# Recurrence stage: both batches transposed at once into two banks, the added identity made by GpSimd, output products with a wait each

## Chip, cores and metric

The kernel runs on the 8 cores of one Trainium2 chip. Each core works on its own 2 of 16 sequences and none waits for another. The metric is the device time of the slowest core in microseconds; lower is better.

## What is computed

A small language-model tower over 16 sequences of 512 tokens with 64 features: an embedding from six tables with a layer norm, a bidirectional recurrence, a product-key memory with causal attention, windowed attention, and a mixture of 8 experts. The change lies in the recurrence:

```python
Bu_r = einsum('blh,ph->blp', x, B_bar_r); Bu_i = einsum('blh,ph->blp', x, B_bar_i)
xs = associative_scan(binop, (Lambda, Bu))            # complex state, 64 per direction, along the sequence
ys = einsum('blp,hp->blh', xs_r, C_real) - einsum('blp,hp->blh', xs_i, C_imag)
y  = gelu(ys + D * x)                                 # one for each direction, the second on x flipped
h  = h + y_forward + flip(y_backward)                 # x is the layer norm of h
```

The rotation of the complex state is taken out of the scan: the inputs are turned by cosine and sine tables, added, scanned with a real decay, and turned back.

## The kernel before

One program, in stages with a barrier of all engines between them (`front`, `ssm_layer`, `memory_turns`, `window_attention`, `experts`). Within a stage each engine has its own hand-written instruction list, and semaphores order them. A stage's sequences are `g` = 0 and 1 (`B` = 2 on a core), of 512 tokens, `TT` = 4 tiles of 128.

`front` ends with a row of filler matmuls on TensorE (`fill(16, 1)`, L426), which is the last work of that stage on any engine. `ssm_layer` (L624 to 787) then runs for the two batches:

- TensorE: waits for `pair_ready`; one `warm_up` (a 128x128 product of the identity that nobody reads, L80); `transposes(0, 0)`: four transposes of `normal` into `bank[0]` (L660); three warm-ups; a wait for `xs_ready`, since the same bank is to be reused; `transposes(1, 1)`; `inputs(0, 0)` and `inputs(1, 1)`: four products each into banks 1 to 4 (L670), for direction 1 first; then for each batch `outputs` (six products into `bank[5 + j % 2]`, direction 0 in partitions 0 to 63 and direction 1 in 64 to 127, L682), `add_directions` (four products with `pair`, which adds both halves, L691) and warm-ups.
- ScalarE: rounds the weights of the memory's heads (`round_heads`, L719 and L720), copies the transposed inputs to `xs` (L712), rounds the other half, rounds half of a table (L727), then Gelu for each batch (L730) and a square root.
- GpSimd: expands `w2` (L739), subtracts the rounded from the raw table (L743), does the same for the heads' weights (two operations, L748), and then, for each batch, sums the two parts of direction 1 (L751).
- VectorE: clears the lower half of `xs` (L758), makes `pair` = left + right half of the identity (L759), and for each batch: four parts (bank times cosine or sine table, L766), the sum of direction 0 (L769), the scans of direction 0 and 1 (L771, L774), and four backs (state times table, L779). Then it adds the result to `h` (L782) and normalises.

The four backs of a batch are in the order direction 0 cosine, direction 0 sine, direction 1 cosine, direction 1 sine. An fp32 product of 512 columns shows as two matmul records.

Of the kernel before, what the change touches and what calls it, by code (L numbers as in the profile page):

```python
# [12 lines left out]
ALU = mybir.AluOpType  # L13
ACT = mybir.ActivationFunctionType
AX = mybir.AxisListType

P = 128
CORES = 8
BATCH, S, D = 16, 512, 64
B = BATCH // CORES  # L20
TT = S // P
# [55 lines left out]
def warm_up(nc, k, n, out=7):  # L77

    for _ in range(n):
        nc.tensor.matmul(k["bank"][out][:, 0:P], k["ident"][:], k["ident"][:], start=True, stop=True)  # L80
# [543 lines left out]
def ssm_layer(nc, io, k):  # L624
# [3 lines left out]


    bank, h, ssm = k["bank"], k["h"], k["ssm"]  # L630
    with ExitStack() as c:
        def sb(name, shape, dt=F32):
            return c.enter_context(nc.sbuf_tensor(f"s_{name}", shape, dt))
# [4 lines left out]
        xs = sb("xs", [P, B, S])  # L638
        part = sb("part", [P, 2, 2, S])
        turned = sb("turned", [P, 2, S])  # L640
# [3 lines left out]
        pair = sb("pair", [P, D])  # L644
# [10 lines left out]
        @block.tensor  # L655
        def _(pe):
            def transposes(g, j):

                for t in range(TT):
                    last = nc.tensor.transpose(bank[0][0:D, t * P:(t + 1) * P], k["normal"][:, g * TT + t, :], k["ident"][:])  # L660
                last.then_inc(turned_t, 1)

            def inputs(g, j):

                pe.wait_ge(blank, 1)
                pe.wait_ge(xs_ready, g + 1)
                for d in (1, 0):
                    for half in range(2):
                        pe.wait_ge(u_used, g * 4 + 2 * (1 - d) + half + 1)
                        nc.tensor.matmul(bank[1 + 2 * d + half][:], ssm["inw"][:, d, half, :], xs[:, j, :],  # L670
                                         start=True, stop=True).then_inc(u_ready, 1)

            def outputs(g, j):

                o = bank[5 + j % 2]
                for n in (2, 0, 1):
                    for d in range(2):
                        if n == 0:
                            pe.wait_ge(backed, 4 * g + 2 * d + 2)
                        w = (ssm["outw"][:, d, 0, :], ssm["outw"][:, d, 1, :], ssm["skip"][:, d, :])[n]  # L680
                        x = (back[:, j % 2, d, 0, :], back[:, j % 2, d, 1, :], xs[:, j, :])[n]
                        last = nc.tensor.matmul(o[d * D:(d + 1) * D, :], w, x, start=(n == 2), stop=(n == 1))  # L682
                last.then_inc(y_ready, 1)

            def add_directions(g, j):

                pe.wait_ge(y_used, g + 1)
                if g:
                    pe.wait_ge(sum_used, g)
                for t in range(TT):  # L690
                    last = nc.tensor.matmul(bank[7][:, t * D:(t + 1) * D], both[:, j % 2, t * P:(t + 1) * P], pair[:],  # L691
                                            start=True, stop=True)
                last.then_inc(sum_ready, 1)

            pe.wait_ge(pair_ready, 1)
            warm_up(nc, k, 1)
            transposes(0, 0)
            warm_up(nc, k, 3)
            pe.wait_ge(xs_ready, 1)
            transposes(1, 1)  # L700
            inputs(0, 0)
            inputs(1, 1)
            for g in range(B):
                outputs(g, g)
                add_directions(g, g)
                warm_up(nc, k, 6 if g == 0 else 10, out=0)

        @block.scalar
        def _(act):
            def copy(g, j):  # L710
                act.wait_ge(turned_t, g + 1)
                nc.scalar.activation(xs[0:D, j, :], bank[0][0:D, :], ACT.Copy).then_inc(xs_ready, 1)  # L712

            mem = k["mem"]

            def round_heads(half):

                rows = slice(half * D, (half + 1) * D)
                nc.scalar.activation(mem["keyhigh"][rows], ssm["keyw"][:], ACT.Copy).then_inc(highs, 1)  # L719
                nc.scalar.activation(mem["wqhigh"][rows], ssm["wq"][:], ACT.Copy).then_inc(highs, 1)  # L720

            round_heads(0)
            copy(0, 0)
            copy(1, 1)
            round_heads(1)
            raw, high, _ = half_table(mem, 1)
            nc.scalar.activation(high, raw, ACT.Copy).then_inc(highs, 1)  # L727
            for g in range(B):
                act.wait_ge(y_ready, g + 1)
                nc.scalar.activation(both[:, g % 2, :], bank[5 + g % 2][:], ACT.Gelu).then_inc(y_used, 1)  # L730
            for g in range(B):
                deviate(nc, k, act, MEMORY, g)

        @block.gpsimd
        def _(pool):
            ch = Chain(pool, weights)
            tail = k["tail"]
            pool.wait_ge(tail["loaded"], TAIL_LOADS * 16)
            ch.add(nc.gpsimd.tensor_tensor(tail["w2"][:], bcast(ssm["w2in"][:].unsqueeze(2), [P, EXPERTS // 2, 2, D]),  # L739
                                           bcast(tail["vmask"][:].unsqueeze(1).unsqueeze(3), [P, EXPERTS // 2, 2, D]), ALU.mult))  # L740
            mem = k["mem"]
            raw, high, low = half_table(mem, 0)
            ch.add(nc.gpsimd.tensor_tensor(low, raw, high.bitcast(F32), ALU.subtract))  # L743
            pool.wait_ge(highs, 2)
            ch.wait()
            for low, raw, high in ((mem["keylow"][0:D], ssm["keyw"][:], mem["keyhigh"][0:D]),
                                   (mem["wqlow"][0:D], ssm["wq"][:], mem["wqhigh"][0:D])):
                ch.link(nc.gpsimd.tensor_tensor(low, raw, high.bitcast(F32), ALU.subtract))  # L748
            for g in range(B):
                pool.wait_ge(u_used, 4 * (g + 1) + 2)  # L750
                nc.gpsimd.tensor_tensor(turned[:, 1, :], part[:, 1, 0, :], part[:, 1, 1, :], ALU.add).then_inc(sums, 1)  # L751

        @block.vector
        def _(e):
            V = nc.vector
            ch = Chain(e, dve)
            e.sem_inc(u_used, 4)
            V.memset(xs[D:P], 0.0).then_inc(blank, 1)  # L758
            V.tensor_tensor(pair[:], k["ident"][:, 0:D], k["ident"][:, D:P], ALU.add).then_inc(pair_ready, 1)  # L759
            for g in range(B):  # L760
                for d in (1, 0):
                    for half, table in enumerate(("cos", "sin")):
                        e.wait_ge(u_ready, 4 * g + 2 * (1 - d) + half + 1)
                        if g and d and half == 0:
                            e.wait_ge(sums, g)
                        V.tensor_tensor(part[:, d, half, :], bank[1 + 2 * d + half][:], along(table, d),  # L766
                                        ALU.mult).then_inc(u_used, 1)
                e.wait_ge(u_used, 4 * g + 8)
                V.tensor_tensor(turned[:, 0, :], part[:, 0, 0, :], part[:, 0, 1, :], ALU.add).then_inc(turned_v, 1)  # L769
                e.wait_ge(turned_v, g + 1)  # L770
                V.tensor_tensor_scan(state[:, g, 0, :], bcast(ssm["decay"][:, 0:1], [P, S]), turned[:, 0, :], 0.0,  # L771
                                     ALU.mult, ALU.add).then_inc(scanned, 1)
                e.wait_ge(sums, g + 1)
                V.tensor_tensor_scan(state[:, g, 1, ::-1], bcast(ssm["decay"][:, 1:2], [P, S]), turned[:, 1, ::-1], 0.0,  # L774
                                     ALU.mult, ALU.add).then_inc(scanned, 1)
                for d in range(2):
                    e.wait_ge(scanned, 2 * g + d + 1)
                    for half, table in enumerate(("cos", "sin")):
                        V.tensor_tensor(back[:, g, d, half, :], state[:, g, d, :], along(table, d), ALU.mult).then_inc(backed, 1)  # L779
            for g in range(B):  # L780
                e.wait_ge(sum_ready, g + 1)
                V.tensor_tensor(h[:, g * TT:(g + 1) * TT, :], h[:, g * TT:(g + 1) * TT, :],  # L782
                                bank[7][:, 0:TT * D].rearrange("p (t d) -> p t d", t=TT), ALU.add).then_inc(sum_used, 1)
                e.wait_ge(sum_used, g + 1)
                measure(nc, k, ch, g, k["normal"])
            for g in range(B):
                ch.add(normalise(nc, k, e, ch, MEMORY, g, k["normal"]))
# [1333 lines left out]
```

## Time and profile before

| | us |
|---|---|
| median of the runs shown | 823.71 (823.56 to 823.85) |
| the profiled run | 823.61 |
| its longest span (core 7) | 821.8 |
| shortest span (core 1) | 813.3 |
| TensorE busy on core 7 | 770.1 (94%) |
| VectorE busy | 706.4 (86%) |
| ScalarE busy | 662.9 (81%) |
| GpSimd busy | 600.0 (73%) |

The recurrence stage lies between about 38.9 and 72.1 us on core 7, a 25th part of the span; most of the rest is the memory stage. A timeline row gives the start and the duration in us, the engine (PE is TensorE's matmuls, PEld its weight loads, DVE VectorE, ACT ScalarE, POOL GpSimd), the line, what is written from what, and how many instructions the row merges; in brackets stands how long the engine had been idle and whose work ended that. Ends of matmuls are modelled.

### The profile page before, as it was taken

What the parts mean: (1) busy time and instruction counts of PE and PEld (TensorE: products, weight loads), DVE (VectorE), ACT (ScalarE), POOL (GpSimd) and SP (SyncE); (2) the same over time, 40 slices, a digit from 0 to 9 for tenths busy, and PEclk for the clock granted to TensorE, in tenths of its full rate; (3) what the DMA queues carried; (4) which work ended last, traced back from release to release, by engine and by line L of the source; (5) the groups of instructions that cost most, each with busy time, mean ns of one, the idle gap of its engine ahead of it and who ended that gap; (6) DMA issues with size and microseconds to landing.
All of it is one profiled execution on the core that took longest, in us unless ns stands there. A gap on an engine that the chain in (4) does not pass through costs nothing. (4 is left out here: it accounts for less than half of the span.)

```text
span 821.8 us, 14471 instructions; the slowest of 8 cores (813.3 to 821.8 us)
## 1 busy us (share of the span) xinstructions
PE 770.1 (94%) x4192; PEld 536.3 (65%) x4192; DVE 706.4 (86%) x2019; ACT 662.9 (81%) x1348; POOL 600.0 (73%) x696
## 2 busy tenths in 40 slices
PE   7687789999999999999999999999999999998886
PEld 6646546666676767666767676767676767676565
DVE  6777589999999999989999999999999997755546
ACT  7522589999898999988989999989899999975541
POOL 1540698888797888887888888888888888873510
PEclk9998799999999999999999999999999999999989
DMA  8200000020002000200020002000200000000000
GB/s 223 93 0 2 1 0 1 1 86 19 1 2 95 9 1 2 103 2 0 2 102 2 2 1 103 1 1 2 102 2 1 2 1 1 1 0 1 2 1 14
DMA packets 4520, 20.23 MB, mean 25 GB/s; under 512 B 2207, under 2 KB 2790, under 8 KB 3386
## 3 DMA queue, kind: packets, MB, share of 16 engines
q1 hardware_dynamic: 4442, 19.30, 7.1%
q8 instruction: 35, 0.57, 0.3%
q14 instruction: 43, 0.35, 0.1%
HBM read 19.04 MB, written 0.26 MB: 23 GB/s over the span
## 5 line engine op out<-in xcount | busy, mean ns | idle before, releaser
L979 POOL TENSOR_TENSOR k_wlow<-k_w,k_whigh 128x512 fp32r<-128x512 f32 x384 | 494.3, 1309 | 85.4 <-ACT k_whigh L1256 85.3
L1445 DVE SCALAR_TENSOR_TENSOR k_w<-bank,k_ew 128x512 f32<-128x512 f32 x512 | 345.6, 680 | 23.6 <-PE bank L1065 14.6
L1252 ACT ACTIVATE k_ew<-bank 128x512 f32<-128x512 f32 x512 | 298.6, 596 | 9.3 <-PE bank L1034 7.2
L1256 ACT ACTIVATE k_whigh<-k_w 128x512 fp32r<-128x512 f32 x384 | 242.4, 631 | 45.0 <-DVE k_w L1445 42.4
L1057 PE MATMUL bank<-k_whigh,k_thigh 128*128 128x512 f32 x384 | 216.2, 563 | 4.0 <-ACT k_kvs L1268 3.6
L1034 PE MATMUL bank<-k_pieces,k_sel 128*128 128x512 f16 x512 | 198.4, 389 | 9.7 <-DVE k_w L1445 8.5
L1065 PE MATMUL bank<-k_wlow,k_thigh 128*128 128x512 f32 x384 | 154.9, 403 | 0.2 <-POOL k_wlow L979 0.2
L1062 PE MATMUL bank<-k_whigh,k_tlow 128*128 128x512 f32 x384 | 154.2, 402 | 0.0
L1060 PE MATMUL bank<-k_w,k_table 128*128 128x512 f32 x256 | 133.3, 602 | 0.0
L1034 PEld LDWEIGHTS bank<-k_pieces,k_sel 128*128 128x128 f16 x512 | 53.9, 106 | 95.1 <-issue 45.1
L1057 PEld LDWEIGHTS bank<-k_whigh,k_thigh 128*128 128x128 f32 x384 | 75.0, 195 | 26.2 <-issue 16.2
L1065 PEld LDWEIGHTS bank<-k_wlow,k_thigh 128*128 128x128 f32 x384 | 72.6, 189 | 16.8 <-POOL k_wlow L979 0.7
L1062 PEld LDWEIGHTS bank<-k_whigh,k_tlow 128*128 128x128 f32 x384 | 73.5, 191 | 9.6
L1146 PEld LDWEIGHTS bank<-k_vp,k_pt 128*128 128x128 f32 x300 | 53.3, 189 | 20.4 <-issue 14.3
L1364 DVE TENSOR_TENSOR k_tlow<-k_table,k_thigh 128x384 fp32r<-128x384 f32 x56 | 57.1, 1019 | 0.0
L1358 DVE CAST k_thigh<-k_table 128x384 fp32r<-128x384 f32 x56 | 52.1, 931 | 1.3 <-DMA k_table<-in_table 1.2
L1146 PE MATMUL bank<-k_vp,k_pt 128*128 128x64 f32 x300 | 47.9, 249 | 0.0
L1060 PEld LDWEIGHTS bank<-k_w,k_table 128*128 128x128 f32 x256 | 45.8, 194 | 2.2
L1245 ACT ACTIVATE k_pieces<-bank 128x1024 f16<-128x1024 f16 x32 | 32.7, 1023 | 2.0 <-PE bank L1024 2.0
L1470 DVE TENSOR_REDUCE k_peak<-bank 128x1 f32<-128x128 f32 (+3 forms) x64 | 30.8, 483 | 2.3 <-PE bank L1118 2.2
L1283 ACT ACTIVATE k_pr<-bank,k_peak 128x128 f32<-128x128 f32 (+3 forms) x60 | 32.0, 533 | 0.0
L1099 PEld LDWEIGHTS bank<-k_wo,k_kvs 128*128 128x128 f32 x128 | 22.4, 190 | 13.1 <-DVE k_ks L1457 9.6
(302 smaller groups left out, 1127.5 us busy)
## 6 DMA issues: line engine op xcount, KB each, us to landing
k_table<-in_table SPq DMA_DIRECT2D x8, 2048.0 KB, 9.1
k_sel<-in_pair_sel SPq DMA_DIRECT2D x1, 512.0 KB
wtab<-in_w_tables SPq DMA_DIRECT2D x1, 288.0 KB, 3.0
bxcx<-in_ssm_bc SPq DMA_DIRECT2D x1, 256.0 KB, 3.1
wk<-in_wq_pk_keys SPq DMA_DIRECT2D x1, 256.0 KB, 5.8
out<-h SPq DMA_DIRECT2D x2, 128.0 KB, 2.0
e_w<-in_w SPq DMA_DIRECT2D x1, 130.0 KB
wq<-in_wq SPq DMA_DIRECT2D x1, 128.0 KB
```

The lines of the kernel that those rows point to most:

```text
L979: G.tensor_tensor(wlow[:, r, :], wt[:, r, :], whigh[:, r, :].bitcast(F32), ALU.subtract).then_inc(s["wlow"], 1)
L1034: T.matmul(Z[jp % 4][:], sel[:, jp // (JT // 4) % 2, jp % (JT // 4), :], pieces[:, n % 2, jp // (JT // 4), :], start=True, stop=True).then ...
L1057: T.matmul(KV[:], thigh[:, hd % 2, at, :], whigh[:, r, :], start=first, stop=False)
L1060: T.matmul(KV[:], table[:, hd % 2, jp, :], wt[:, r, :], start=first, stop=end).then_inc(s["product"], 1)
L1062: T.matmul(KV[:], tlow[:, hd % 2, at, :], whigh[:, r, :], start=False, stop=False)
L1065: T.matmul(KV[:], thigh[:, hd % 2, at, :], wlow[:, r, :], start=False, stop=end).then_inc(s["product"], 1)
L1146: last = T.matmul(to[:, 0:D], turned[:, x * P:(x + 1) * P], vp[:, x, :], start=(x == 0), stop=(x == it))
L1252: A.activation(ew[:, g % 4, :], Z[g % 4][:], ACT.Exp).then_inc(s["exp"], 1)
L1256: A.activation(whigh[:, g % RING, :], wt[:, g % RING, :], ACT.Copy).then_inc(s["whigh"], 1)
L1358: V.tensor_copy(high, raw).then_inc(s["thigh"], 1)
L1364: V.tensor_tensor(low, raw, high.bitcast(F32), ALU.subtract).then_inc(s["tlow"], 1)
L1445: V.scalar_tensor_tensor(wt[:, g % RING, :], Z[g % 4][:], -SHIFT, ew[:, g % 4, :], ALU.is_ge, ALU.mult).then_inc(s["weight"], 1)
```

## The change

- `bank[0]` and `bank[6]` take the transposed inputs of batch 0 and 1, so neither set of transposes waits; both come first in TensorE's list, and all warm-ups of the head (8 instead of 4) behind them.
- `pair` is made by GpSimd, as its first instruction of the stage, and TensorE waits for it only ahead of `add_directions(0, 0)`.
- ScalarE copies both inputs first and rounds the heads' weights afterwards.
- GpSimd's sum of batch 0 stands ahead of the two subtractions for the heads, instead of behind them, and it waits for that sum's end.
- The output products run direction by direction, each behind a wait for its own back; before, the first product of each direction waited for both of that direction's backs.

```diff
+    XT = (bank[0], bank[6])
...
-                    last = nc.tensor.transpose(bank[0][0:D, t * P:(t + 1) * P], k["normal"][:, g * TT + t, :], k["ident"][:])
+                    last = nc.tensor.transpose(XT[j][0:D, t * P:(t + 1) * P], k["normal"][:, g * TT + t, :], k["ident"][:])
...
-                for n in (2, 0, 1):
-                    for d in range(2):
-                        if n == 0:
-                            pe.wait_ge(backed, 4 * g + 2 * d + 2)
-                        w = (ssm["outw"][:, d, 0, :], ssm["outw"][:, d, 1, :], ssm["skip"][:, d, :])[n]
-                        x = (back[:, j % 2, d, 0, :], back[:, j % 2, d, 1, :], xs[:, j, :])[n]
-                        last = nc.tensor.matmul(o[d * D:(d + 1) * D, :], w, x, start=(n == 2), stop=(n == 1))
+                for d in range(2):
+                    nc.tensor.matmul(o[d * D:(d + 1) * D, :], ssm["skip"][:, d, :], xs[:, j, :], start=True, stop=False)
+                for d in range(2):
+                    for half in range(2):
+                        pe.wait_ge(backed, 4 * g + 2 * d + half + 1)
+                        last = nc.tensor.matmul(o[d * D:(d + 1) * D, :], ssm["outw"][:, d, half, :], back[:, j % 2, d, half, :],
+                                                start=False, stop=(half == 1))
...
                 if g:
                     pe.wait_ge(sum_used, g)
+                else:
+                    pe.wait_ge(pair_ready, 1)
...
-            pe.wait_ge(pair_ready, 1)
-            warm_up(nc, k, 1)
-            transposes(0, 0)
-            warm_up(nc, k, 3)
-            pe.wait_ge(xs_ready, 1)
-            transposes(1, 1)
+            for g in range(B):
+                transposes(g, g)
+            warm_up(nc, k, 8)
...
-                nc.scalar.activation(xs[0:D, j, :], bank[0][0:D, :], ACT.Copy).then_inc(xs_ready, 1)
+                nc.scalar.activation(xs[0:D, j, :], XT[j][0:D, :], ACT.Copy).then_inc(xs_ready, 1)
...
-            round_heads(0)
-            copy(0, 0)
-            copy(1, 1)
-            round_heads(1)
+            for g in range(B):
+                copy(g, g)
+            for half in range(2):
+                round_heads(half)
...
             ch = Chain(pool, weights)
+            nc.gpsimd.tensor_tensor(pair[:], k["ident"][:, 0:D], k["ident"][:, D:P], ALU.add).then_inc(pair_ready, 1)
...
+            pool.wait_ge(u_used, 4 + 2)
+            nc.gpsimd.tensor_tensor(turned[:, 1, :], part[:, 1, 0, :], part[:, 1, 1, :], ALU.add).then_inc(sums, 1)
+            pool.wait_ge(sums, 1)
             pool.wait_ge(highs, 2)
...
-            for g in range(B):
+            for g in range(1, B):
                 pool.wait_ge(u_used, 4 * (g + 1) + 2)
...
-            V.tensor_tensor(pair[:], k["ident"][:, 0:D], k["ident"][:, D:P], ALU.add).then_inc(pair_ready, 1)
```

## Rows read from the trace of the kernel before

**Rows 1.** Table of cores: span, mean granted TensorE clock.

```profile
core 5: 814.5 us, clock 0.983
...
core 7: 821.8 us, clock 0.975
```

**Rows 2.** TensorE, core 7, timeline: start, duration, line, operation, count.

```profile
37.25 1.39 PE L399 MATMUL bank<-ones 128*128 128x128 f32 x11
43.47 0.49 PE L80 MATMUL bank<-ident 128*128 128x128 f32 x2 [4.83 <-DVE s_pair L759]
...
46.67 7.36 PE L670 MATMUL bank<-s_xs,ssm_inw 128*128 128x512 f32 x16
```

**Rows 3.** Timeline of VectorE, core 7, 35 to 85 us.

```profile
39.27 0.91 DVE L758 MEMSET s_xs<- 64x1024 f32 x1 [3.54 <-PEq L210]
40.21 3.21 DVE L759 TENSOR_TENSOR s_pair<-ident 128x64 f32<-128x64 f32 x1
48.05 0.69 DVE L766 TENSOR_TENSOR s_part<-bank,ssm_cos 128x512 f32<-128x512 f32 x1 [4.64 <-PE bank L670]
48.91 0.69 DVE L766 TENSOR_TENSOR s_part<-bank,ssm_sin 128x512 f32<-128x512 f32 x1 [0.17 <-PE bank L670]
...
51.35 0.69 DVE L769 TENSOR_TENSOR s_turned<-s_part 128x512 f32<-128x512 f32 x1
52.08 1.22 DVE L771 TENSOR_TENSOR_SCAN s_state<-ssm_decay,s_turned 128x512 f32<-128x512 f32 x1
...
55.52 0.69 DVE L779 TENSOR_TENSOR s_back<-s_state,ssm_cos 128x512 f32<-128x512 f32 x1
56.12 0.69 DVE L779 TENSOR_TENSOR s_back<-s_state,ssm_sin 128x512 f32<-128x512 f32 x1
```

**Rows 4.** Timeline of GpSimd, core 7, 35 to 85 us.

```profile
38.92 1.04 POOL L739 TENSOR_TENSOR e_w<-e_w2in,w_vmask 128x512 f32<-128x512 f32 x1 [8.04 <-SPq L631]
39.92 3.42 POOL L743 TENSOR_TENSOR k_tlow<-k_table,k_thigh 128x1536 fp32r<-128x1536 f32 x1
43.48 2.34 POOL L748 TENSOR_TENSOR k_keylow<-keyw,k_keyhigh 64x1024 fp32r<-64x1024 f32 x1
45.90 1.26 POOL L748 TENSOR_TENSOR k_wqlow<-wq,k_wqhigh 64x512 fp32r<-64x512 f32 x1
49.75 1.28 POOL L751 TENSOR_TENSOR s_turned<-s_part 128x512 f32<-128x512 f32 x1 [2.59 <-DVE s_part L766]
```

**Rows 5.** Timeline of all engines, core 7, from 25 us: both engines at once.

```profile
27.52 2.34 POOL L473 TENSOR_TENSOR ssm_sin<-outer 128x1024 f32<-128x1024 f32 x1
27.59 2.30 DVE L511 TENSOR_SCALAR n_var<-n_mean_var 128x4 f32<-128x4 f32 x1
...
31.80 0.17 DVE L511 TENSOR_SCALAR n_var<-n_mean_var 128x4 f32<-128x4 f32 x1
```

**Rows 6.** Timeline of ScalarE, core 7, 35 to 85 us.

```profile
44.78 0.59 ACT L712 ACTIVATE s_xs<-bank 64x512 f32<-64x512 f32 x1 [4.29 <-PE bank L660]
...
58.83 0.60 ACT L730 ACTIVATE s_both<-bank 128x512 f32<-128x512 f32 x1 [6.92 <-PE bank L682]
```

**Rows 7.** Busy time by stretch, core 7; then granted clock, DMA share, GB/s.

```profile
37.00:38.70 1.70, 1.64 (x14) 1.45 (x13) 0.00 (x0) 0.00 (x0) 0.00 (x0) 0.98 0.00 0
44.00:47.00 3.00, 3.00 (x15) 2.78 (x14) 0.00 (x0) 0.68 (x2) 2.92 (x2) 0.50 0.00 0
```

**Rows 8.** Timelines of TensorE, core 7 and core 5, where the next stage starts.

```profile
72.12 1.03 PE L1152 MATMUL bank<-ident,normal 128*64 128x128 f32 x8 [1.37 <-PEq L631]
...
71.52 1.04 PE L1152 MATMUL bank<-ident,normal 128*64 128x128 f32 x8 [1.37 <-PEq L631]
```

**Rows 9.** Costliest groups, in the page: busy, mean ns, idle before.

```profile
L1445 DVE SCALAR_TENSOR_TENSOR k_w<-bank,k_ew 128x512 f32<-128x512 f32 x512 | 345.6, 680 | 23.6 <-PE bank L1065 14.6
```

**Rows 10.** Timeline of TensorE's weight loads, core 7, 56.8 to 58.9 us.

```profile
56.86 0.20 PEld L682 LDWEIGHTS bank<-s_back,ssm_outw 128*64 128x64 f32 x4 [1.01 <-DVE s_back L779]
...
57.77 0.14 PEld L682 LDWEIGHTS bank<-s_back,ssm_outw 128*64 128x64 f32 x1 [0.29 <-issue]
```

## The prediction

> **What bounds the kernel now.** I read first the table of cores [rows 1]. The slowest core, 7, has a span of 821.8 us; the program took 823.61 us in the profiled run, so 1.8 us lie around the span, and the median of the runs shown, 823.71, is 0.1 above it. Every sum below starts from 823.61. The page's chain of waits covers only the end of the program, so for a stage at 39 to 72 us I went by the timelines of the engines, one after another: the reader is to see which engine starts last after each hand-over.
>
> TensorE ends its fill at 37.25 + 1.39 = 38.64 and then does nothing until 43.47, because its first wait is for the added identity [rows 2]. VectorE clears `xs` from 39.27 to 40.18 and then spends 3.21 us on the addition of two 128x64 halves, 40.21 to 43.42 [rows 3]. The reason stands in GpSimd's rows: its subtraction of the table runs 39.92 to 43.34 [rows 4], and the small addition ends 0.08 us after it. The same is seen earlier, where both engines meet: a TENSOR_SCALAR over four columns takes 2.30 us beside a GpSimd operation that ends at 29.86, and 0.17 us with GpSimd idle [rows 5]. So VectorE stands still while GpSimd has an operation running, in some forms of instruction at least. From 43.47 on the order is a chain: transposes, copy, input products (46.67), VectorE's parts (48.05, 48.91), sum of the parts (51.35), scans, backs, outputs, Gelu, added directions, normalisation, and the next stage at 72.12 [rows 2, 3, 6, 8]. VectorE has no gap inside it that the input side could fill, so what the first part gains is carried to the end of the stage unless VectorE is held again.
>
> **The change, part by part.** *The head.* The new transposes wait for nothing. GpSimd and VectorE start the stage at 38.92 and 39.27, 0.28 and 0.63 us after TensorE's fill has ended [rows 3, 4]; I let TensorE start at 38.96, near the first of them. It does eight transposes in 1.03 us in the next stage [rows 8], so here they end at 39.99. The first four are done by 39.6, ScalarE's copies take 0.59 each [rows 6], and `xs` is there for batch 0 at 40.2, when the clearing (40.18) is done too. Eight warm-ups are 16 records; the fill's 11 records took 1.39 us with the last one's tail, 0.11 to 0.12 each [rows 2], so 16 cost 1.87 from about 39.78. The input products begin at 41.65 instead of 46.67. The granted clock is 0.98 from 37.00 to 38.70 and 0.50 from 44.00 to 47.00, after the 4.83 us without work [rows 7]; without that idle time I take the high level (2.4 GHz) for the new head. Eight products took 7.36 us, of which 0.86 each is VectorE's pace (48.91 less 48.05) [rows 2, 3]: 7 x 0.86, plus 1.02 for the last, is 7.04, so 0.32 was lost to the low clock, and the first part follows 1.38 - 0.32 = 1.06 after the first product. That gives 42.71 and 43.57 for the first two parts: **5.34 us earlier** than 48.05 and 48.91.
>
> *The addition on GpSimd.* It reads an eighth of the columns of the 1.04 us operation behind it [rows 4]; its cost lies between nothing and 1.04, I take 0.25. It moves the subtraction of the table to about 40.2 to 43.6. The new place of the sum of batch 0 is ready at 43.57 + 0.84 = 44.41 (49.75 less 48.91), so there is 0.8 us of slack, and even at the upper end of the bound the sum is late by no time. `pair` itself is next read by `add_directions`, some 15 us later. The copies now stand ahead of `round_heads` on ScalarE: the first roundings lay before between the stage's start and GpSimd's use at 43.48, 4.6 us at most [rows 4], so behind the copies (40.8) they are done by 45.4, before GpSimd asks for them at 45.8. The second bank costs nothing: bank 6 is first written by the outputs of batch 1.
>
> *What GpSimd does next, and whom it holds.* Before, the two subtractions for the heads (2.34 and 1.26 us) ran 43.48 to 47.16, while VectorE had nothing to do. Now they stand behind the sum of batch 0. The sum is ready to start 0.84 after the second part starts and takes 1.28; 0.08 to 0.14 later the first subtraction starts [rows 4], at 43.57 + 2.24 = 45.81. VectorE's own sum starts 2.44 after the second part (51.35 less 48.91), at 46.01. GpSimd is first by 0.2 us. Both inputs of VectorE's sum lie in SBUF, as they did for the slow addition. I therefore let it wait until 45.81 + 2.34 = 48.15 and end at 48.7 (between 0.08 and 0.69 after, from the slow addition and the undisturbed sum; its 512 columns are nearer to the second), instead of 46.70: **2.0 us lost**. The second subtraction, asked for at 48.23, waits in turn and runs from 48.7 to 49.96; VectorE's scan follows its sum by 0.04 and would be held from 48.74: it would end 1.1 us late. Whether a scan is held at all, no row shows; its cost is between nothing and 1.26, and I take **1.1**, because its two tensors lie in SBUF as in the rows that show holding, and the parts that read PSUM (0.68 mean beside a GpSimd that works most of the time [rows 9]) are the form that is not held. The Trainium skill ("SBUF — State Buffer", Who interferes with whom) states that a VectorE instruction with two SBUF inputs contends with a GpSimd instruction that reads SBUF, and that whichever is issued first holds the other off entirely; by it the scan is held as well and the sum is the one I take, by the elementwise rows alone it would be 1.1 us better. Behind this the two subtractions are over, and backs and parts run as before. Of the waits that GpSimd gets ahead of the subtractions (the parts, its own sum, the rounded heads), only the subtractions are queued behind, and nobody reads their results before the stage that starts at 72.12. No DMA is moved; the tail's loads, for which GpSimd waits, have landed when its first operation starts at 38.92.
>
> *The output products.* The last back of a batch ends at 56.12 + 0.69 = 56.81 and Gelu starts at 58.83 [rows 3, 6]. Between them TensorE starts four weight loads at 56.86 (two products side by side, one per half of the columns of the array) and the last load of the last product at 57.77 [rows 10]. The backs end 0.60 apart. In the new order the first product of direction 1 needs only the back that ends 0.60 earlier. If it may run beside direction 0's second product, as those two do now, the last product starts about 0.5 us sooner than now and Gelu gains 0.5 to 0.65; if the new order makes them follow each other, four products from 55.06 at 0.86 end no more than 0.1 sooner. I take **0.55**, bounds 0.1 and 0.65. Only batch 1's counts; batch 0's is hidden behind VectorE's work on batch 1.
>
> *Sum:* 5.34 - 2.0 - 1.1 + 0.55 = 2.8 us. 823.61 - 2.8 = **820.8 us**. The next stage has all its inputs long before and should start 2.8 us earlier on each core.
>
> **The rivals.** (1) *VectorE isn't held.* The sum and the scans run beside GpSimd. Against it: the 3.21 and 2.30 us [rows 3, 5]; for it: none of these rows is a 512-column sum or a scan. It gives 5.34 + 0.55 = 5.9 us: 817.7. (2) *Only the sum is held*, because the scan is of another kind or wins the race against the second subtraction: 5.34 - 2.0 + 0.55 = 3.9: 819.7. (3) *The clock falls in the new head*, and transposes and warm-ups take twice as long (1.03 + 1.87 = 2.9 us more), which leaves 2.8 - 2.9: 823.7. Against it: the eight transposes at 72.12 took 1.03 us after a pause of 1.37 us, longer than the new one [rows 8]; for it: the high level had been back only since about 37 [rows 7]. (4) *Slower than before: the stage behind pays in clock.* From its first transposes to the end core 5 needs 814.5 - 71.52 = 743.0 us, core 7 821.8 - 72.12 = 749.7 for the same work [rows 1, 8]. So one and the same program varies by 6.7 us there. If an earlier start moves the slowest core to a worse course by more than 2.8 us, the change is lost; at half of that spread the time is 824.2, at the whole 827.5; I name 825. Against it: both runs before agree within 0.3 us.
>
> **How the numbers follow.** Chances: forecast 0.45, (1) 0.15, (2) 0.14, (3) 0.10, (4) 0.10, and 0.06 for a luckier course of the clock, below 817. The range from 817.2 to 824.0 takes in the forecast with its bounds (a tail worth 0.1, 821.3; a sum that ends early), (1), (2) and (3), and leaves out 0.16. About 2% (16 us) is what a measurement of this kernel can tell from no change. The whole stage from 38.6 to 72.1 is 33.5 us long and at most 6 of them are in play, so faster by over 2% has 0.01, slower by over 2% has 0.01, and within 2% 0.98.
>
> **What the changed profile would show.** The first transposes near 39.0 and the first part near 42.7, if TensorE's head is right; the granted clock near 1.0 from 39 to 48. VectorE's sum of batch 0 with a duration near 2.7 us, and the first scan near 2.3, if GpSimd holds them; 0.69 and 1.22, if not. The small addition on GpSimd under 1 us. From the last back to Gelu about 1.5 us instead of 2.02. The next stage near 69.3 on core 7. The prediction is wrong if GpSimd's sum starts late (the race then goes to VectorE), or if the next stage begins early and its 749.7 us grow or shrink.

## The result and the profile after

| | before | after |
|---|---|---|
| median of all runs, us | 822.97 (24 runs) | 819.05 (25 runs) |
| ratio, fast runs, 95% interval | | 0.9953 (0.9936 to 0.997) |
| longest span, profiled run | 821.8 (core 7) | 816.1 (core 2) |
| recurrence stage, each core | 32.85 to 33.34 | 29.73 to 29.75 |
| from the next stage's first transposes to the end, each core | 743.0 to 749.7 | 743.1 to 748.5 |

The kernel is 0.47% faster, about 3.9 us (2.5 to 5.3), less than the 2% that would count as a clear step. It was forecast at 820.8 us, 2.8 us faster. "Recurrence stage" is here and below the time from the start of VectorE's clearing of `xs` to the next stage's first transposes; in the kernel before these are 39.27 [rows 3] and 72.12 [rows 8] on core 7, 32.85 us. In most of the kernels below it agrees on all eight cores to some hundredths of a microsecond (in the kernel before and in `e4_onlyout` three cores need 0.5 to 0.8 us more, all of it ahead of the first part), while whole runs differ by several; so the stage's length is what tells the kernels below apart. The last line of the table is the same for both kernels within the spread of their cores: behind the stage no gain or loss can be seen in these two profiles, though a spread of 6 us could hide one of a microsecond. The moment at which the stage starts varies too (35.3 to 38.8 us in the run after, 36.3 to 39.3 before), so the forecast's absolute times for the profile after (39.0, 42.7, 69.3) are to be compared as distances from the start of the stage. The ratio leaves disturbed executions out; the medians hold all.

The timeline of TensorE after, on core 2, answers to [rows 2] and the first of [rows 8]:

```profile
37.54 1.04 PE L661 MATMUL bank<-ident,normal 128*64 128x128 f32 x8 [0.30 <-PEq L210]
38.41 1.95 PE L80 MATMUL bank<-ident 128*128 128x128 f32 x16
40.20 7.03 PE L671 MATMUL bank<-s_xs,ssm_inw 128*128 128x512 f32 x16
...
51.09 4.35 PE L682 MATMUL bank<-s_back,ssm_outw 128*64 128x512 f32 x8 [2.85 <-DVE s_back L782]
...
67.61 1.03 PE L1155 MATMUL bank<-ident,normal 128*64 128x128 f32 x8 [1.37 <-PEq L632]
```

The pause of 4.83 us has become 0.30, and the products of 512 columns run at the high clock from the start (granted clock 1.00; 7.03 us instead of 7.36). A new pause of 2.85 us stands ahead of the outputs of batch 0. The reason is in VectorE's timeline, which answers to [rows 3]:

```profile
37.87 0.91 DVE L762 MEMSET s_xs<- 64x1024 f32 x1 [1.91 <-PEq L210]
41.26 0.69 DVE L769 TENSOR_TENSOR s_part<-bank,ssm_cos 128x512 f32<-128x512 f32 x1 [2.48 <-PE bank L671]
42.12 0.69 DVE L769 TENSOR_TENSOR s_part<-bank,ssm_sin 128x512 f32<-128x512 f32 x1 [0.17 <-PE bank L671]
...
44.56 2.57 DVE L772 TENSOR_TENSOR s_turned<-s_part 128x512 f32<-128x512 f32 x1
47.17 2.17 DVE L774 TENSOR_TENSOR_SCAN s_state<-ssm_decay,s_turned 128x512 f32<-128x512 f32 x1
49.26 1.19 DVE L777 TENSOR_TENSOR_SCAN s_state<-ssm_decay,s_turned 128x512 f32<-128x512 f32 x1
...
59.48 0.69 DVE L782 TENSOR_TENSOR s_back<-s_state,ssm_cos 128x512 f32<-128x512 f32 x1
60.09 0.69 DVE L782 TENSOR_TENSOR s_back<-s_state,ssm_sin 128x512 f32<-128x512 f32 x1
```

The first part comes 3.39 us after the clearing begins, instead of 8.78. Then the sum takes 2.57 instead of 0.69 and the scan 2.17 instead of 1.22. VectorE shows as busy in both; the duration alone gives the waiting away. Beside it GpSimd's timeline, which answers to [rows 4]:

```profile
37.52 0.32 POOL L737 TENSOR_TENSOR s_pair<-ident 128x64 f32<-128x64 f32 x1 [6.42 <-SPq L632]
...
38.80 3.44 POOL L744 TENSOR_TENSOR k_tlow<-k_table,k_thigh 128x1536 fp32r<-128x1536 f32 x1
42.89 1.27 POOL L746 TENSOR_TENSOR s_turned<-s_part 128x512 f32<-128x512 f32 x1 [0.65 <-DVE s_part L769]
44.24 2.34 POOL L752 TENSOR_TENSOR k_keylow<-keyw,k_keyhigh 64x1024 fp32r<-64x1024 f32 x1
46.66 1.59 POOL L752 TENSOR_TENSOR k_wqlow<-wq,k_wqhigh 64x512 fp32r<-64x512 f32 x1
```

The long subtraction starts 0.32 us ahead of VectorE's sum and ends at 46.58; the sum ends 0.55 later, at 47.13. The short one then runs 1.59 instead of 1.26, because it waits for the sum, and holds the scan. The addition of the identity's halves, which took VectorE 3.21 us, takes GpSimd 0.32.

Of the tail, ScalarE's timeline shows Gelu of batch 1 1.41 us after the last back (60.78), where it was 2.02 [rows 6]:

```profile
62.19 0.60 ACT L730 ACTIVATE s_both<-bank 128x512 f32<-128x512 f32 x1 [6.12 <-PE bank L682]
```

TensorE's weight loads on the same core, which answer to [rows 10]:

```profile
59.90 0.14 PEld L682 LDWEIGHTS bank<-s_back,ssm_outw 128*64 128x64 f32 x1 [0.29 <-DVE s_back L782]
60.22 0.24 PEld L682 LDWEIGHTS bank<-s_back,ssm_outw 128*64 128x64 f32 x3 [0.19 <-DVE s_back L782]
```

Each product has two loads, eight in all; two came before these, two come after. Of the three at 60.22, right behind the end of the third back (59.48 + 0.69), one is left of direction 0's second product and two belong to direction 1's first: these two products run side by side, and only direction 1's second waits for the last back.

Busy time by stretch on core 2 (as in [rows 7]: PE, PEld, DVE, ACT, POOL, then the granted clock):

```profile
40.00:48.00 8.00, 8.00 (x24) 3.25 (x22) 6.17 (x6) 5.05 (x6) 7.20 (x4) 1.00 0.00 0
48.00:51.00 3.00, 0.24 (x2) 0.00 (x0) 3.00 (x4) 0.00 (x0) 0.26 (x1) 1.00 0.00 0
51.00:54.00 3.00, 2.91 (x6) 1.17 (x7) 3.00 (x7) 0.00 (x0) 0.00 (x0) 0.56 0.00 0
```

The head keeps 2.4 GHz. After the new pause TensorE on this core is down to 1.2 GHz for most of 51 to 54 us, and the outputs of batch 0 take 4.35 us. Of the eight cores, with the same pause of 2.85 or 2.86 us, four have such a fall (4.32 to 4.67 us) and four have none (3.13 us). VectorE is busy all that time, and the stage has the same length on all eight, so the fall costs nothing.

### The profile page after: what moved, and what is told of

It reads as the page before. It is cut to its first block and busy times, and to the rows that moved or that the text cites. A ratio compares the mean times of both kernels' runs of the same rounds, so it can differ in the third digit from the quotient of the medians.

```text
span 816.1 us, 14488 instructions; the slowest of 8 cores (809.6 to 816.1 us)
## 1 busy us (share of the span) xinstructions
PE 771.0 (94%) x4200; PEld 537.7 (66%) x4200; DVE 706.0 (87%) x2018; ACT 663.1 (81%) x1348; POOL 600.8 (74%) x697
```

## The experiments

Theory: all of the gain is TensorE's earlier head and a shorter tail; VectorE gives 3 us of it back, because GpSimd's two subtractions hold its two-tensor operations. Rivals: the sum and the scan are slow for a reason of their own; the order of the outputs brings nothing by itself; the stage behind carries part of the difference. "Stage" is the median of the eight cores of the profiled run.

| kernel | stage, us | first part after | sum, first scan of batch 0 | last back to Gelu |
|---|---|---|---|---|
| before | 32.87 | 8.78 | 0.69, 1.22 | 2.02 |
| changed | 29.74 | 3.39 | 2.57, 2.17 | 1.41 |
| `e1_spread` | 27.07 | 3.39 | 0.69, 1.22 | 1.42 |
| `e2_oldout` | 30.34 | 3.39 | 2.57, 2.17 | 2.02 |
| `e3_oldsum` | 29.06 | 3.39 | 0.74, 2.17 | 1.42 |
| `e4_onlyout` | 32.27 | 8.79 | 0.69, 1.22 | 1.42 |
| `e5_onlypair` | 29.66 | 3.28 | 0.84, 2.17 | 2.02 |
| `e7_twice` | 31.83 | 3.39 | 2.57, 3.25 | 1.42 |
| `e8_memset` | 26.91 | 3.40 | 0.69, 1.22 | 1.42 |
| `e6_spread_warm2` | 25.86 | 2.13 | 0.74, 1.23 | 1.42 |

**The changed kernel again** (`a_after`), for company on one chip.

> The changed kernel once more, beside the others on the same chip. Theory (VectorE is held by GpSimd's two subtractions; all of the gain lies in the recurrence stage): from the clearing of xs to the next stage's first transposes 29.7 us on every core, 32.9 before; the time 3 to 4 us under the kernel before. Rival (the clock of the memory stage carries part of the gain): the stretch from those transposes to the end differs between the two kernels by more than the cores of one run differ among themselves (about 6 us).

Measured: 819.12 us against 823.7, ratio 0.9935 (0.9914 to 0.9955). Stage 29.74 on every core, to 0.01, and 743.0 to 748.6 us behind it, where the cores of the kernel before need 743.0 to 749.7. So the memory stage's spread is there in both, and the rival as it was worded did not come. A smaller shift is not excluded: the interval of the ratio is 3.7 to 7.1 us, and the stage accounts for 3.1.

**The subtractions moved** (`e1_spread`).

```diff
-            pool.wait_ge(sums, 1)
             pool.wait_ge(highs, 2)
             ch.wait()
-            for low, raw, high in ((mem["keylow"][0:D], ssm["keyw"][:], mem["keyhigh"][0:D]),
-                                   (mem["wqlow"][0:D], ssm["wq"][:], mem["wqhigh"][0:D])):
-                ch.link(nc.gpsimd.tensor_tensor(low, raw, high.bitcast(F32), ALU.subtract))
-            for g in range(1, B):
-                pool.wait_ge(u_used, 4 * (g + 1) + 2)
-                nc.gpsimd.tensor_tensor(turned[:, 1, :], part[:, 1, 0, :], part[:, 1, 1, :], ALU.add).then_inc(sums, 1)
+            pool.wait_ge(backed, 4)
+            ch.link(nc.gpsimd.tensor_tensor(mem["wqlow"][0:D], ssm["wq"][:], mem["wqhigh"][0:D].bitcast(F32), ALU.subtract))
+            pool.wait_ge(sums, 1)
+            pool.wait_ge(u_used, 8 + 2)
+            nc.gpsimd.tensor_tensor(turned[:, 1, :], part[:, 1, 0, :], part[:, 1, 1, :], ALU.add).then_inc(sums, 1)
+            pool.wait_ge(backed, 8)
+            ch.link(nc.gpsimd.tensor_tensor(mem["keylow"][0:D], ssm["keyw"][:], mem["keyhigh"][0:D].bitcast(F32), ALU.subtract))
```

> The changed kernel with GpSimd's two subtractions for the heads moved to where VectorE reads at most one tensor from SBUF: the short one behind the four backs of batch 0, the long one behind those of batch 1. Theory (GpSimd holds VectorE's sum and first scan): the sum of batch 0 falls from 2.57 to 0.69 us, the first scan from 2.17 to 1.22, the stage from 29.7 to 26.7 us, and the time by 3 us more, near 816. Rival (the sum and the scan are slow for another reason, such as the first use of their code or the state of the banks): both keep their durations and the stage stays at 29.7. A third outcome: the gain is lost again at the end of the stage, because the long subtraction holds VectorE's normalisation of batch 0; then the stage is between 27 and 29.

VectorE, `e1_spread`, core 1:

```profile
45.94 0.69 DVE L772 TENSOR_TENSOR s_turned<-s_part 128x512 f32<-128x512 f32 x1
46.67 1.22 DVE L774 TENSOR_TENSOR_SCAN s_state<-ssm_decay,s_turned 128x512 f32<-128x512 f32 x1
...
51.92 0.68 DVE L769 TENSOR_TENSOR s_part<-bank,ssm_sin 128x512 f32<-128x512 f32 x1
...
53.82 0.90 DVE L772 TENSOR_TENSOR s_turned<-s_part 128x512 f32<-128x512 f32 x1
...
60.91 1.02 DVE L102 TENSOR_SCALAR n_var<-n_mean_var 128x4 f32<-128x4 f32 x1
```

GpSimd, the same core:

```profile
51.57 1.26 POOL L750 TENSOR_TENSOR k_wqlow<-wq,k_wqhigh 64x512 fp32r<-64x512 f32 x1 [6.03 <-DVE s_back L782]
52.91 1.27 POOL L753 TENSOR_TENSOR s_turned<-s_part 128x512 f32<-128x512 f32 x1
59.57 2.34 POOL L755 TENSOR_TENSOR k_keylow<-keyw,k_keyhigh 64x1024 fp32r<-64x1024 f32 x1 [5.39 <-DVE s_back L782]
```

Both operations of batch 0 are back at their own durations, and the stage is 2.67 us shorter. The rival is out. VectorE's part at 51.92, which reads one of its two tensors from PSUM, takes its usual 0.68 us inside the short subtraction. My 26.7 us was too low by the arithmetic: 29.74 less 1.88 and 0.95 is 26.91; the other 0.16 is the sum of batch 1, which GpSimd's own sum holds (0.90), since the short subtraction delays that. The four-column TENSOR_SCALAR at 60.91 is held for 0.85 us, in time that VectorE had to spare; so, although 27.07 lies at the edge of the third outcome's 27 to 29, that outcome's cause cost nothing. In time: 816.9 us, ratio 0.991 (0.9881 to 0.994).

**The old order of the outputs** (`e2_oldout`), and **the new order alone** (`e4_onlyout`). The edit is the third hunk of the change, taken back in the first and made by itself in the kernel before in the second.

> The changed kernel with the old order of the output products. Theory (the new order is worth about 0.6 us, once, at batch 1): last back to Gelu 2.0 us instead of 1.41, stage 30.35 instead of 29.74. Rival (the new order is worth nothing, the shorter tail came from elsewhere): stage 29.74.

> The kernel before with nothing but the new order of the output products. Theory (a separate gain of 0.6 us behind the last back, whatever the head does): last back to Gelu 1.41 us instead of 2.02, stage 32.26 instead of 32.87. Rival (it works only together with the earlier head): no change, 32.87.

Stages of 30.34 and 32.27: the new order is worth 0.60 us in both surroundings, and Gelu's distance from the last back moves by just that (2.02 and 1.42). Single executions do not show it: `e4_onlyout` took 824.23 beside 820.63 for the kernel before. The same holds for the other kernels that ran once: `e2_oldout` took 819.17, `e3_oldsum` 820.62, `e5_onlypair` 820.08, `e7_twice` 818.60 and `e8_memset` 813.86. What is said of them rests on the stage's length, not on the time.

**GpSimd's sum back behind the subtractions** (`e3_oldsum`).

```diff
-            pool.wait_ge(u_used, 4 + 2)
-            nc.gpsimd.tensor_tensor(turned[:, 1, :], part[:, 1, 0, :], part[:, 1, 1, :], ALU.add).then_inc(sums, 1)
-            pool.wait_ge(sums, 1)
...
-            for g in range(1, B):
+            for g in range(B):
```

> The changed kernel with GpSimd's sum of batch 0 behind the two subtractions, as it was. Theory (whoever is issued first holds the other, and the subtractions cost VectorE wherever they meet its two-tensor operations): the long subtraction now starts at once behind the table's and ends about when VectorE's sum wants to start, so the sum is held only about 0.1 to 0.2 us, the first scan by the short subtraction about 1.1, and the second scan waits for GpSimd's sum, itself late: first back within 0.5 us of the changed kernel's, so the stage is 29.2 to 30.2 us. Rival (moving the sum ahead was needed for the gain): the stage grows by the 3.7 us of the two subtractions, to 32 or more.

GpSimd, core 1, whose stage starts at 39.66:

```profile
44.19 2.35 POOL L749 TENSOR_TENSOR k_keylow<-keyw,k_keyhigh 64x1024 fp32r<-64x1024 f32 x1
46.62 1.59 POOL L749 TENSOR_TENSOR k_wqlow<-wq,k_wqhigh 64x512 fp32r<-64x512 f32 x1
48.30 2.06 POOL L752 TENSOR_TENSOR s_turned<-s_part 128x512 f32<-128x512 f32 x1
```

VectorE, the same core:

```profile
46.36 0.74 DVE L769 TENSOR_TENSOR s_turned<-s_part 128x512 f32<-128x512 f32 x1
47.13 2.17 DVE L771 TENSOR_TENSOR_SCAN s_state<-ssm_decay,s_turned 128x512 f32<-128x512 f32 x1
50.39 1.22 DVE L774 TENSOR_TENSOR_SCAN s_state<-ssm_decay,s_turned 128x512 f32<-128x512 f32 x1 [1.09 <-POOL s_turned L752]
```

The long subtraction now ends at 46.54, only 0.18 us after VectorE's sum has begun; the sum loses 0.05 us, the scan is held, and GpSimd's sum in turn is held by the scan (2.06 instead of 1.27) and keeps the second scan waiting 1.09 us. All in all the stage is 0.68 us shorter than in the changed kernel: moving the sum ahead was a loss.

**Only the addition on GpSimd** (`e5_onlypair`). Two lines of the kernel before: the `pair` addition leaves VectorE's list and becomes GpSimd's first instruction. One bank and both waits of TensorE stay.

> The kernel before with nothing but the added identity made by GpSimd; one bank, the waits and every order stay. Theory (the head's gain is VectorE's addition no longer standing behind GpSimd's 3.42 us; the second bank adds little): first part about 3.9 us after the clearing of xs begins (8.78 before, 3.39 in the changed kernel). From there GpSimd's operations meet VectorE's again: sum, scan or second scan are held, and the stage is 29.5 to 30.5 us. Rival (without the second bank the transposes of batch 1 still wait and most of the 5.4 us stays lost): first part later than 6 us, stage over 31.

VectorE, core 1, where the clearing begins at 38.83:

```profile
42.11 0.69 DVE L766 TENSOR_TENSOR s_part<-bank,ssm_cos 128x512 f32<-128x512 f32 x1 [2.37 <-PE bank L670]
...
45.41 0.84 DVE L769 TENSOR_TENSOR s_turned<-s_part 128x512 f32<-128x512 f32 x1
```

The first part comes after 3.28 us (3.9 had been expected), 0.11 earlier than in the changed kernel with its two banks, and the stage is 29.66. These two lines alone shorten the stage by 3.21 us, 0.08 more than the whole change does. The two heads differ in more than the bank, though: this one has 4 warm-ups, the changed kernel 8, and they lie on TensorE's path (`e6_spread_warm2`, below).

**The long subtraction twice** (`e7_twice`) and **MEMSETs in place of the subtractions** (`e8_memset`).

```diff
             for low, raw, high in ((mem["keylow"][0:D], ssm["keyw"][:], mem["keyhigh"][0:D]),
+                                   (mem["keylow"][0:D], ssm["keyw"][:], mem["keyhigh"][0:D]),
```

```diff
-                ch.link(nc.gpsimd.tensor_tensor(low, raw, high.bitcast(F32), ALU.subtract))
+                ch.link(nc.gpsimd.memset(low.bitcast(F32), 0.0))
```

> The changed kernel with the long subtraction made twice by GpSimd, same result. Theory (each GpSimd operation holds the VectorE operation that is issued behind it, in the order of issue): sum of batch 0 held as before (2.57), first scan held by the second long subtraction, about 3.2 us instead of 2.17, second scan by the short one, about 2.3 instead of 1.19; stage 32.0 us, 2.3 more. Rival (VectorE's waiting operations are let through first after one GpSimd operation): sum 2.57, scans 2.17 and 1.19 or less, stage 29.7.

> The changed kernel with GpSimd's two subtractions for the heads replaced by a MEMSET of the same tiles, so the low parts of the heads' weights are left out of the result. Theory (what VectorE waits for is the interface through which GpSimd reads SBUF, and a MEMSET reads nothing; the Trainium skill, SBUF - State Buffer, Who interferes with whom, says so): sum 0.69, first scan 1.22, stage 26.7 us. Rival (any GpSimd operation that runs holds VectorE): sum and scan are held for as long as the two MEMSETs last.

GpSimd and VectorE in `e7_twice`, core 3:

```profile
43.48 5.09 POOL L753 TENSOR_TENSOR k_keylow<-keyw,k_keyhigh 64x1024 fp32r<-64x1024 f32 x2
48.65 2.06 POOL L753 TENSOR_TENSOR k_wqlow<-wq,k_wqhigh 64x512 fp32r<-64x512 f32 x1
```

```profile
43.80 2.57 DVE L773 TENSOR_TENSOR s_turned<-s_part 128x512 f32<-128x512 f32 x1
46.41 3.25 DVE L775 TENSOR_TENSOR_SCAN s_state<-ssm_decay,s_turned 128x512 f32<-128x512 f32 x1
49.58 2.21 DVE L778 TENSOR_TENSOR_SCAN s_state<-ssm_decay,s_turned 128x512 f32<-128x512 f32 x1
```

One GpSimd operation more holds one VectorE operation more: sum, scan and second scan, each once; the stage grows by 2.09 us (2.3 expected). Each of these subtractions waits for the end of the one before it (`ch.link`), so the next one is issued only when VectorE's operation already stands waiting. GpSimd and VectorE in `e8_memset`, core 4:

```profile
45.97 0.94 POOL L752 MEMSET k_keylow<- 64x1024 f32 x1
46.97 0.52 POOL L752 MEMSET k_wqlow<- 64x512 f32 x1
```

```profile
46.30 0.69 DVE L772 TENSOR_TENSOR s_turned<-s_part 128x512 f32<-128x512 f32 x1
47.03 1.22 DVE L774 TENSOR_TENSOR_SCAN s_state<-ssm_decay,s_turned 128x512 f32<-128x512 f32 x1
```

The sum starts in the middle of the first MEMSET and takes 0.69 us, the scan starts inside the second and takes 1.22. So it is not any work of GpSimd that holds VectorE: subtractions, which read SBUF, do, and MEMSETs, which only write it, do not. That fits what the page "SBUF — State Buffer" of the Trainium skill states (Who interferes with whom): a VectorE instruction with two SBUF inputs contends with a GpSimd instruction that reads SBUF, not with one that only writes it. The stage of 26.91 is what 29.74 less the two holds gives; the 26.7 expected had the same slip in the sum as for `e1_spread`.

**Fewer warm-ups** (`e6_spread_warm2`): `e1_spread` with `warm_up(nc, k, 2)` instead of 8, and `e1_spread` again (`e1b_spread`) beside it.

> The changed kernel with GpSimd's two subtractions moved as in e1_spread, and 2 instead of 8 warm-ups ahead of the input products. Theory (TensorE's head now sets VectorE's first part, the warm-ups are on that path, and the clock does not need them after the fill of the stage before): first part 1.3 us earlier, at 2.1 us after the clearing of xs begins instead of 3.39; about 0.2 us of it is given back, because GpSimd's subtraction of the table ends at 4.4 us and its sum of batch 0 then runs into VectorE's; stage 26.0 us instead of 27.07, granted clock 1.0 through the input products. Rival (without the warm-ups the clock falls in the input products): the parts are 1.7 us apart instead of 0.86 and the stage is 27 us or more.

> The kernel of e1_spread again, on the same chip as e6_spread_warm2: stage 27.07 us on every core, and a time about 1 us above that of e6_spread_warm2 and 6 us below the kernel before.

TensorE, `e6_spread_warm2`, core 6, where the clearing begins at 38.64:

```profile
38.31 1.03 PE L661 MATMUL bank<-ident,normal 128*64 128x128 f32 x8 [0.30 <-PEq L210]
39.18 0.61 PE L80 MATMUL bank<-ident 128*128 128x128 f32 x4
39.63 7.10 PE L671 MATMUL bank<-s_xs,ssm_inw 128*128 128x512 f32 x16
...
47.81 3.13 PE L682 MATMUL bank<-s_back,ssm_outw 128*64 128x512 f32 x8
```

The products keep the high clock (granted 1.00 from 39.6 to 46.7, 7.10 us for the 16), the first part comes 1.26 us earlier, and the stage is 25.86. The sum of batch 0 is held for 0.05 us, not 0.2. There is no pause ahead of the outputs of batch 0 here, and they take 3.13 us, as on those cores of the changed kernel where the clock did not fall. In time: 814.06 us against 823.65, ratio 0.9893 (0.9879 to 0.9908); `e1b_spread` 816.8, ratio 0.9911 (0.9893 to 0.9928), 2.7 us above it by the medians where about 1 had been expected, while the stages differ by 1.2. `e6_spread_warm2` is the best version of the study, 9 us or 1.1% below the kernel before.

## Why the prediction held, and where it missed

| step | forecast, us | measured, us |
|---|---|---|
| head: first part earlier | 5.34 | 5.39 |
| the addition on GpSimd | 0.25, bounds 0 and 1.04 | 0.32 |
| sum of batch 0 held | 2.0 | 1.88 |
| first scan held | 1.1 | 0.95 |
| tail | 0.55 | 0.60 |
| stage shorter | 2.8 | 3.1 |
| time | 820.8 | 819.05 |

*The head.* From the end of the fill to TensorE's first transposes, the copies and the first part, the sum went through as worked out, and `e6_spread_warm2` shows that the warm-ups lie on that path.

*Who holds whom.* The forecast's race, GpSimd first by 0.2 us, went that way (0.32 us). Rivals 1 and 2 (not held; only the sum held) fell with the 2.57 and 2.17 us, and `e1_spread`, `e7_twice` and `e8_memset` show the cause. That a scan is held was taken without a row; it is. Both holds were taken 0.12 to 0.15 us too long.

*The tail.* Direction 1's first product runs beside direction 0's second, as the weight loads at 60.22 show: 0.60 of at most 0.65 us, alone or with the head.

*What was missed.* I booked the 5.34 us to the head as a whole; `e5_onlypair` shows that the addition's move alone brings the first part 5.5 us forward. The rest of the head (the second bank, the copies first, four more warm-ups) brings nothing more when taken together. That does not show that the second bank is worth nothing: in `e6_spread_warm2` six warm-ups fewer gave 1.26 us, 0.21 each, so by an estimate from these numbers the changed head with the old number of four warm-ups would have its first part after 3.39 - 4 x 0.21 = 2.55 us, 0.7 ahead of `e5_onlypair`. What the bank brings, the added warm-ups take back; no run has the bank with four of them. The forecast priced these warm-ups, as part of the path, and did not ask whether they were needed. I also took the new place of GpSimd's sum as part of the path without asking what the old place would cost: it would have been 0.68 us better (`e3_oldsum`). From the kernels: 3.21 for the addition, 0.60 for the outputs, less 0.68 for the moved sum, is 3.13 of the 3.13 us of stage. TensorE's new pause of 2.85 us and the low clock that followed it on four cores were not in the forecast; they cost nothing, as VectorE covers them.

*The rest of the time.* The time fell by 3.9 us, the stage by 3.1, or 3.6 on the three cores that had needed 33.3 us, where the head's first warm-ups had taken 0.79 to 0.80 us instead of 0.49 to 0.60. For this comparison the difference lies within the interval of the ratio (2.5 to 5.3 us). For the repeats it does not: `a_after` has 3.7 to 7.1 us against 3.1 us of stage, and `e6_spread_warm2` 7.6 to 10.0 against 7.0. The mean span of all eight cores over the runs behind the ratio of `a_after` says the same: 817.4 and 813.2 us, 4.2 apart, where the mean stage is 3.3 shorter. So a part of the gain in time, in the order of a microsecond, lies outside the stage and is not explained; that the time fell by more than the 2.8 us forecast is no merit of the working. Rivals 3 and 4 (a low clock in the new head; a worse course of the clock behind the stage) did not come: the head has 1.00, and the stretch behind takes 743 to 750 us with either kernel. What makes it vary by 6 us from core to core was not looked into, and a gain of a microsecond there would not show in single profiles.

## What to carry to other kernels

When an instruction takes much longer than its size asks for, look at what the other engine of the pair VectorE and GpSimd runs at that moment: the waiting is booked as busy time. Before moving work forward on one of the two, lay both lists side by side, and put GpSimd's SBUF reads beside VectorE's PSUM reads; that placement was worth 2.7 us here, nearly as much as the whole change. And of a change in several parts, one may carry the gain and another cost something: here two lines shortened the stage as much as all of it.

## What the runs showed of the hardware

- A TENSOR_TENSOR_SCAN of VectorE with both tensors in SBUF is held by a GpSimd subtraction just as a TENSOR_TENSOR is (2.17 and 3.25 us instead of 1.22), and holds one in turn (2.06 instead of 1.27).
- With three subtractions of GpSimd in a row, each waiting for the end of the one before, VectorE's waiting operation came in between each time (2.57, 3.25 and 2.21 us in `e7_twice`). That is what the order of issue gives; whether subtractions issued without such waits would let VectorE in was not run.
- A GpSimd MEMSET of 64x1024 takes 0.94 us and did not hold a sum of two SBUF tensors that started inside it (0.69); one of 64x512 (0.52 us) did not hold a scan (1.22).
- Pauses of TensorE ahead of the outputs of batch 0, by the time that these eight records then took (3.13 us at the high clock, 3.9 to 4.9 with a fall): 2.2 us, no fall on any of eight cores (`e3_oldsum`); 2.85 us, a fall on four of eight (`after`; 0.56 of the granted clock over the next 3 us on core 2); 2.92 us, on four of eight (`e5_onlypair`); 3.46 us (`e2_oldout`) and 4.95 us (`e7_twice`), on all eight. The pauses of 0.30 us at the head were not followed by a fall. So one core's profile does not tell whether a pause of about 3 us costs the clock.
